# Mixture-of-experts stage: sorted rows loaded in ten transfers, 38 slots instead of 39, one wait fewer at slot groups

## The edit

The sorted rows are loaded by ten DMAs of four tiles, each with its own semaphore, and TensorE waits for those of a group only as it transposes it. VectorE's copy of all token numbers, which needs all ten, moves from ahead of the slot loop to its third turn. The number of slots is bounded with the seven real experts' padding in place of eight: 38 instead of 39. Rows of the empty expert, which are sorted last, can then lie beyond the last slot, so expert_y is filled with zeros by a new DMA in the delta rule, beside the fill of sorted_x. The last group has two slots, and it is transposed and copied with its own width. At the start of a group, from the second on, TensorE no longer waits for the down product of three slots before.

```diff
--- before.py
+++ after.py
@@ -475,6 +475,8 @@
                 sp.wait_ge(s_zero, 2)
                 sp.dma_start(rows[:, :, 0:P], bc(zero[:, :], 1, NSA)).then_inc(s_filled, 16)
                 sp.dma_start(rows[:, :, P], free[:, :], allow_slow_non_contiguous=True).then_inc(s_filled, 16)
+                sp.dma_start(g.expert_y[0:g.NT * P, :].rearrange("(n p) c -> p n c", p=P),
+                             bc(zero[:, :], 1, g.NT)).then_inc(s_filled, 16)
 
 
                 sp.wait_ge(s_w, M)
@@ -482,7 +484,7 @@
                 sp.wait_ge(s_xp, M)
                 sp.dma_start(g.x[:, :, :], g.x_dram.rearrange("b t c -> (b t) c").rearrange(
                     "(n p) c -> p n c", p=P)).then_inc(s_x, 16)
-                sp.wait_ge(s_filled, 32)
+                sp.wait_ge(s_filled, 48)
                 sp.wait_ge(s_x, 16)
 
             @block.tensor
@@ -1228,7 +1230,8 @@
     NX = E - 1
     HID = din["L0_ffn_ws_up"].shape[1]
     HC = HID // P
-    NS = (NT * P + E * (P - 1)) // P
+
+    NS = (NT * P + NX * (P - 1)) // P
     ALPHA = 2.0
     TB = T // P
     bank = g.bank
@@ -1267,7 +1270,8 @@
         s_wx = core.sem("M_experts_loaded")
         s_c, s_ex, s_sub, s_oh, s_cnt, s_dve, s_slot = (
             core.sem("R_" + n) for n in ("const", "exp", "sub", "onehot", "count", "dve", "slot"))
-        s_sc, s_ld = core.sem("X_scattered"), core.sem("X_sorted_loaded")
+        s_sc = core.sem("X_scattered")
+        s_ld = [core.sem(f"X_sorted_loaded{q}") for q in range(NG)]
         s_up, s_gt, s_silu, s_h, s_y, s_yadd = (core.sem("X_s_" + n) for n in ("up", "gate", "silu", "h", "y", "yadd"))
         s_xt, s_xe, s_eu, s_eg, s_es, s_eh, s_ey, s_ye, s_yo, s_su, s_sg = (
             core.sem("X_e_" + n) for n in ("xT", "xT_evac", "up", "gate", "silu", "hT", "y", "y_evac", "y_written",
@@ -1289,7 +1293,9 @@
                              din["L0_ffn_w_down"].rearrange("e (c p) n -> p (e c) n", p=P)).then_inc(s_wx, 16)
                 rot.load(sp)
                 sp.wait_ge(s_sc, 16 * NT)
-                sp.dma_start(xd[:, :, :], g.sorted_x.rearrange("(n p) c -> p n c", p=P)).then_inc(s_ld, 16)
+                for q in range(NG):
+                    sp.dma_start(xd[:, q * 4:(q + 1) * 4, :], g.sorted_x[q * 4 * P:(q + 1) * 4 * P, :].rearrange(
+                        "(n p) c -> p n c", p=P)).then_inc(s_ld[q], 16)
                 sp.wait_ge(s_yo, 16 * NS)
                 for b in range(B):
                     sp.dma_start(xn[:, b * TB:(b + 1) * TB, :], g.expert_y[b * T:(b + 1) * T, :].rearrange(
@@ -1370,13 +1376,13 @@
                 pe.wait_ge(s_h, FIRST * HC)
                 pe.wait_ge(s_yadd, FIRST)
                 pe.wait_ge(s_te, 1)
-                pe.wait_ge(s_ld, 16)
                 pe.wait_ge(s_wx, 48)
 
                 def x_columns(q):
                     if q >= 1:
                         pe.wait_ge(s_xe, q)
-                    for t in range(4):
+                    pe.wait_ge(s_ld[q], 16)
+                    for t in range(min(4, NS - 4 * q)):
                         tr = nc.tensor.transpose(bank(4)[:, t * P:(t + 1) * P], xd[:, q * 4 + t, 0:P], g.ident[:, :])
                     tr.then_inc(s_xt, 1)
 
@@ -1394,8 +1400,6 @@
                 experts_of = {}
                 for j in range(NS):
                     if j % 4 == 0 and j // 4 + 1 < NG:
-                        if j >= 4:
-                            pe.wait_ge(s_ey, j - 2)
                         x_columns(j // 4 + 1)
                     e = pe.value_load(tile_expert[0:1, j:j + 1], min_val=0, max_val=NX - 1)
                     experts_of[j] = e
@@ -1440,7 +1444,8 @@
                     act.wait_ge(s_xt, q + 1)
                     if q >= 2:
                         act.wait_ge(s_eg, (q - 1) * 4)
-                    nc.scalar.copy(xdT[:, q % 2, :], bank(4)).then_inc(s_xe, 1)
+                    w = min(4, NS - 4 * q) * P
+                    nc.scalar.copy(xdT[:, q % 2, 0:w], bank(4)[:, 0:w]).then_inc(s_xe, 1)
 
                 def y_evac(j):
                     act.wait_ge(s_ey, j + 1)
@@ -1576,8 +1581,6 @@
                 rot.angles(dve)
                 add_shared(FIRST - 1)
                 rot.tables(dve)
-                dve.wait_ge(s_ld, 16)
-                v.tensor_copy(token[:, :], xd[:, 0:NS, P]).then_inc(s_tok, 1)
 
                 def slot_weights(j):
                     e = dve.value_load(tile_expert[0:1, j:j + 1], min_val=0, max_val=NX - 1)
@@ -1590,6 +1593,10 @@
                 slot_weights(0)
                 slot_weights(1)
                 for j in range(NS):
+                    if j == 2:
+                        for q in range(NG):
+                            dve.wait_ge(s_ld[q], 16)
+                        v.tensor_copy(token[:, :], xd[:, 0:NS, P]).then_inc(s_tok, 1)
                     dve.wait_ge(s_es, j + 1)
                     dve.wait_ge(s_eu, j + 1)
                     if j >= 2:
```

## The program it belongs to

```python
x = x + attn0(layernorm(x))           # gated delta rule
x = x + moe(layernorm(x))             # below
x = x + attn1(layernorm(x))           # softmax attention
x = x + channel_mix(layernorm(x))

def moe(x, ...):                      # x [8, 512, 128], E = 8, TOPK = 2
    probs = softmax(x @ w_router)
    topk_vals, topk_idx = top_k(probs, TOPK)
    up   = einsum('btd,edh->ebth', x, w_up)            # 7 experts, hidden 512
    gate = silu(einsum('btd,edh->ebth', x, w_gate))
    exp_out = einsum('ebth,ehd->ebtd', up * gate, w_down)
    idx = topk_idx[..., 0]            # the best expert only; index 7 selects nothing
    sel = (idx[None] == arange(7)[:, None, None])
    out = ALPHA * topk_vals[..., 0:1] * einsum('ebt,ebtd->btd', sel, exp_out)
    shared = x @ ws_up * silu(x @ ws_gate) @ ws_down
    return out + shared
```

## Where the time went without the edit

| | |
|---|---|
| time, median of 3 runs | 899.82 us (898.64 to 903.94) |
| the profiled execution: its time, its span | 898.42 us, 896.7 us |
| busy over the span: PE, DVE, POOL, ACT | 652.5, 613.0, 431.9, 363.1 us |
| stretch 521 to 529 us: PE busy, granted clock | 0.00 us, 0.65 |
| stretch 529 to 537 us: PE busy, granted clock | 7.15 us, 0.50 |
| stretch 537 to 650 us: PE busy, granted clock | 110.52 us, 1.00 |
| load of the sorted rows (line 1292): issued at; 2580 KB, from issue to landing | 517.53 us; 11.4 us |
| loads of expert_y (line 1295): eight of 256 KB, median from issue to landing | 5.0 us |
| fill of sorted_x (line 476): issued at; 2560 KB, from issue to landing | 82.10 us; 17.6 us |

### Its profile

The page is one execution under the profiler, slowest core; times in us unless marked ns, Lnnn a source line. Parts: engine busy times, 40 slices in busy tenths (PEclk is TensorE's granted clock), DMA queues, the critical chain, the costliest instruction groups (busy, mean ns, idle before and its releaser), DMA issues. The chain is left out here.

```text
span 896.7 us, 10673 instructions
## 1 busy us (share of the span) xinstructions
PE 652.5 (73%) x3119; PEld 427.8 (48%) x3119; DVE 613.0 (68%) x1537; ACT 363.1 (40%) x758; POOL 431.9 (48%) x411
## 2 busy tenths in 40 slices
PE   4892743475467437536799959999976989999676
PEld 2340422342344224224656659999944544444355
DVE  5995779599999999982655433333376667667467
ACT  0775412132332233210832245555425146566474
POOL 1404447969879855602106702333340557676204
PEclk9996975786788768657879969999996999999969
DMA  4367700000000003003171140000030000000002
GB/s 110 76 153 140 55 1 0 0 0 1 1 0 1 0 0 95 1 0 82 48 255 44 54 121 19 26 24 23 28 97 10 1 0 1 1 1 1 1 4 90
DMA packets 44376, 35.11 MB, mean 39 GB/s; under 512 B 10128, under 2 KB 34864, under 8 KB 44320
## 3 DMA queue, kind: packets, MB, share of 16 engines
q1 hardware_dynamic: 42048, 29.77, 14.5%
q0 software_dynamic: 2272, 4.67, 1.6%
HBM read 16.11 MB, written 9.41 MB: 28 GB/s over the span
## 5 line engine op out<-in xcount | busy, mean ns | idle before, releaser
L525 PE MATMUL bank<-work,ident 128*128 128x512 f32 x128 | 75.3, 754 | 81.0 <-POOL work L459 72.8
L713 ACT ACTIVATE B_P<-B_S,B_Gam 128x64 f32<-128x64 f32 x128 | 52.6, 411 | 192.9 <-DVE B_S L901 185.9
L459 POOL TENSOR_TENSOR work<-B_S,q 128x1024 f32<-128x1024 f32 x28 | 72.3, 2627 | 40.6 <-issue 33.0
L525 PEld LDWEIGHTS bank<-work,ident 128*128 128x128 f32 x128 | 30.6, 247 | 120.5 <-POOL work L459 74.1
L1320 POOL DMA_INDIRECT expert_y<-X_xd,M_token x39 | 37.5, 961 | 97.2 <-ACT X_xd L1448 97.2
L1805 POOL TENSOR_TENSOR U_p<-U_p,U_sum 128x512 f32<-128x512 f32 x64 | 65.2, 1042 | 33.2 <-DVE U_sum L1875 33.1
L1597 DVE TENSOR_TENSOR X_eT<-X_sg,bank 128x512 f32<-128x512 f32 x39 | 26.8, 687 | 69.6 <-PE bank L1388 63.2
L901 DVE TENSOR_REDUCE B_S<-B_P 128x64 f32<-128x320 f32 x128 | 61.7, 482 | 4.3 <-DVE B_P L891 0.4
L1870 DVE TENSOR_REDUCE U_nmax<-bank 128x1 f32<-128x512 f32 x64 | 40.8, 681 | 31.5 <-PE bank L1751 31.2
L886 DVE TENSOR_REDUCE B_X<-B_P 128x32 f32<-128x288 f32 x128 | 57.8, 452 | 4.7
L891 DVE TENSOR_TENSOR B_P<-B_X,bank 128x256 f32<-128x256 f32 x128 | 53.7, 419 | 7.5 <-PE bank L513 3.6
(11 more groups left out here) (312 smaller groups left out, 1643.6 us busy)
## 6 DMA issues: line engine op xcount, KB each, us to landing
X_xd<-sorted_x SPq DMA_DIRECT2D x1, 2580.0 KB, 11.4
sorted_x<-B_zero SPq DMA_DIRECT2D x1, 2560.0 KB, 17.6
A_x<-in_L_attn_hidden SPq DMA_DIRECT2D x8, 256.0 KB, 4.5
q<-A_proj SPq DMA_DIRECT2D x8, 256.0 KB, 3.3
x<-A_proj SPq DMA_DIRECT2D x8, 256.0 KB, 4.0
v<-A_proj SPq DMA_DIRECT2D x8, 256.0 KB, 4.6
C_oT<-v SPq DMA_DIRECT2D x8, 256.0 KB, 5.0
work<-expert_y SPq DMA_DIRECT2D x8, 256.0 KB, 5.0
```

The costliest lines, as they stand in the source:

```text
L459: return eng.tensor_tensor(out[:, :, i, :, :], S[:, st:st + NB, :, :].rearrange("p n v k -> p k n v"), bc(q4[:, :, chunks(m), i], 3, D), A ...
L525: nc.tensor.matmul(bank(O_BANK), g.ident[:, :], ot[:, k * TC * D:(k + 1) * TC * D], start=(k == 0), stop=False)
L713: nc.scalar.activation(P2[:, n % 2, :, :, C].rearrange("p v k -> p (v k)"), S[:, n % SR, :, :].rearrange("p v k -> p (v k)"), ACT.Copy, sc ...
```

## Forecast, written ahead of the run

The prediction took TensorE to set the pace in the expert stage, gapless in the slot loop and idle before it for the one load. Gains of 5.0 + 2.7 + 4.2 = 11.9 us gave about 888 us, range 883.5 to 892.

## Measured

Change in run time: -1.6%.

The changed kernel takes 886.97 us (median of 4 runs, 885.95 to 888.34) where the kernel before took 901.88 us beside it (4 runs, 898.64 to 904.46). The ratio is 0.9842 with a 95% interval of 0.9816 to 0.9868: 1.6% faster, 11.9 to 16.6 us of 901.88.

A forecast was written before the change was run, and what follows sets the result against it.

The forecast's parts named there:

- The start of the loop: Ahead of the slot loop: first expert matmul near 526.9 instead of 531.91, VectorE's rotary tables ending last; 5.0 us earlier.
- The low clock: In the first slots of the loop: TensorE's low clock will probably remain; no gain was counted.
- One slot less: In the slot loop: one plain slot of 2.68 us fewer, worth 2.7 us.
- The wait at groups: Where a slot opens a group: gaps of 0.25 and 0.32 us around the transposes mostly go, 4.2 us at eight groups.
- The fill of zeros: On a queue that nothing waits for until hundreds of microseconds later: counted as nothing.
- The feared chain of ten transfers: Strongest way to be slower: transfers land serially, 5.0 us each, VectorE stands some 30 us in third slot; about 918 us.
- The serial tail: What follows the slots is serial, so the gains, 11.9 us in sum, should reach the kernel's end.

## Afterwards

### Why the prediction was right

The forecast was 888 us by three terms that add up to 11.9 us; measured were 886.97 us, and 14.9 us between the medians (11.9 to 16.6 by the interval of the ratio).

The main cause of the measured gain is that TensorE, which paces the slot loop, has about 13 us less to do or to wait for in the stretch from the load of the sorted rows to the end of the slots: 131.58 us before, 118.33 after in the traces. The three parts of the change, each made alone (the ten transfers with the later token copy, the wait at groups taken away, 38 slots with the fill), shorten this stretch by 5.23, 4.90 and 2.69 us, in sum 12.82, and their times fall by 0.62%, 0.51% and 0.40%, in sum 1.53%, where the whole change falls by 1.58%. In medians against 900.47 us (14 runs of the kernel before) they are 5.0, 4.8 and 3.0 us faster, in sum 12.8, and the whole change, though not timed beside those runs, 13.5. So the parts hardly interact, and the gain is that of this stage to within the scatter. The sum of 11.9 us was a little short of the 13.25 us that the stage gave in the traces; that 888 came within about 1 us of the median is in part luck, since the median of the kernel before was 899.82, 901.88 or 900.47 us by the runs that one takes.

- **The start of the loop, forecast 5.0 us earlier: 4.62.** The step was that, with the rows there earlier, VectorE's rotary tables would be what ends last. The trace shows it: TensorE waits 2.06 us for VectorE's copy of the first slot's weights, which follows the rotary tables after 1.05 us of loading a register (0.92 us in the estimate). The first transposes ran 4.5 us after the first issue, where the prediction took some four without a row for it; it did not matter, since they were no longer what ended last. With the ten transfers kept but the token copy put back ahead of the loop, the first expert matmul fell back from 9.76 to 13.38 us after the first issue and the kernel from a ratio of 0.984 to 0.990: the split needs the later copy. The later copy without the split was not run.
- **The low clock, said to remain: part of it went.** TensorE ran its first expert matmuls at the lower of its two levels (1.2 GHz, granted clock 0.50 from 529 to 537 us before) after 8.46 us without work. Before, the first three half-slots of eight matmuls took 5.2 us from start to start of the fourth (531.91 to 537.12); after, 4.1 us (529.30 to 533.38). About 0.4 us of that goes back, since the third slot then waits for its up weights, which VectorE copies behind its first product. With the transfers and the copy changed alone the loop got 0.56 us shorter. The sum held nothing for this.
- **One slot less, forecast 2.7 us: 2.69** with 38 slots and the fill alone.
- **The wait at groups, forecast "most of" 0.57 us at eight groups, 4.2 us: 4.90.** The slot that opens a group fell from 3.74 to 3.12 us, by 0.62, so all of both gaps went and 0.05 us more; the term was sized too small, the reason was right. With the wait alone removed it is also 3.12 us, so the gap behind the transposes, where the expert's number is loaded into a register, came with the wait. The likely reading is that, with no wait ahead of it, that load is done while the matmuls before it still run; the runs show only that the gaps went.
- **The fill of zeros, forecast to cost nothing: nothing clear of the scatter** in the delta rule where it runs. From the fill of sorted_x to the load of x the three traces with it take 264.80, 264.89 and 265.14 us, the three without it 264.17 to 264.94. The one fill takes 18.9 us to land, and the load of x that follows it is issued some 255 us later. But a later stretch is 1 us longer in each of the three traces with the fill (the last section has it), so that it costs nothing at all is not shown.
- **The feared chain of ten transfers did not form.** The way to be slower was that they land one after another, 5.0 us each, and VectorE stands some 30 us at the token copy. They were issued over 7.03 us and land in 5.2 us each (median); with the token copy put back ahead of the loop, it ran as soon as the last was there, 11.7 us after the first issue, and the single load had taken 11.4.
- **The serial tail, said to hand the gains on whole: mostly.** In the traces the end of the expert stage, behind the last slot, takes 42.97 us where it took 41.33. VectorE adds the experts' rows there, and in the changed kernel GpSimd's first product began 0.02 us ahead of VectorE's first add, before 0.65 us behind it:

The kernel before (timeline; VectorE's four adds, GpSimd's first product, the next matmul of the shared expert):

```profile
659.14 1.92 DVE L1605 SCALAR_TENSOR_TENSOR x<-work,M_weight,x 128x128 f32<-128x128 f32 x4
...
659.79 1.12 POOL L1327 TENSOR_TENSOR work<-work,M_weight 128x512 f32<-128x512 f32 x1 [8.98 <-DMA work<-expert_y]
...
662.87 1.13 PE L1361 MATMUL bank<-work 128*128 128x512 f32 x2 [1.56 <-DVE X_hT L1499]
```

The changed kernel:

```profile
647.89 1.04 POOL L1333 TENSOR_TENSOR work<-work,M_weight 128x512 f32<-128x512 f32 x1 [8.32 <-DMA work<-expert_y]
647.91 4.73 DVE L1612 SCALAR_TENSOR_TENSOR x<-work,M_weight,x 128x128 f32<-128x128 f32 x4
...
654.45 1.58 PE L1367 MATMUL bank<-work 128*128 128x512 f32 x2 [4.38 <-DVE X_hT L1504]
```

The same four adds take 1.92 us before and 4.73 after, and TensorE waits 4.38 us instead of 1.56 behind them. The Trainium skill, page "SBUF — State Buffer", section "Who interferes with whom", states that an instruction of VectorE with two inputs in SBUF contends with one of GpSimd that reads SBUF, and that the order of issue decides which of them is held up. The 1.92 and 4.73 us agree with it, and so do the last four adds, which run when GpSimd is done and take 1.13 us in both kernels.

All sixteen adds together take 8.61 us before and 10.18 after, and TensorE's last 32 matmuls of the shared expert start 22.67 us into this end of the stage before and 24.26 after: that is 1.59 of the 1.64 us. It is not the only way to lose them. With the token copy put back ahead of the loop the adds take 8.61 us and those matmuls start after 22.67 us, as in the kernel before, but they run at a granted clock of 0.69 in place of 1.00 and take 5.42 us instead of 3.84; that end of the stage takes 42.48 us. In all five traces of altered kernels it takes 42.48 to 43.07 us, so the 41.33 of the kernel before is the one that stands apart; whether its other runs had it was not traced.

What stays open: the difference of the medians (14.9 us) is larger than that of the traces (10.1 us of span). The traced execution of before was below all of its timed runs and that of after the slowest of its four. The runs' mean granted clocks go with this. The traced execution of before had 0.858, while 14 other runs of that kernel had 0.848 to 0.856, and the slowest of them, 904.98 us, had the 0.848; the traced execution of after had 0.854, its other three runs 0.858 to 0.860. Where single runs of the two kernels had the same mean clock they differ by 10.9 us (899.27 and 888.34 at 0.854) and 11.0 us (898.42 and 887.43 at 0.858). These are two pairs only, and what makes the clock differ from run to run was not traced. In the traces the changed kernel also reaches the expert stage 2.45 us later, 1.08 of it in the stretch shown in the last section.

### What to carry to other kernels

Where an engine waits for one large load, ask what else stands behind the same semaphore: here the split was worth most of its gain (3.6 of 4.6 us) only together with moving a copy on another engine that needed all of the data, to a point where its wait is covered. A semaphore wait in the middle of a TensorE stream that is satisfied as soon as the work ahead of it ends still costs, since the engine runs dry: 0.62 us each time here, more than the 0.42 us of the transposes' weight loads that it stood ahead of. Work that exists only for a bound (a slot that no expert can need) was worth its full 2.7 us here, where it lay on the pacing engine.

### What the runs showed of the hardware

A stretch that no part of the change touches, from the reload of the delta rule's output to the start of the expert stage, took 37.67, 37.67 and 37.73 us in the three traces without the fill and 38.65, 38.65 and 38.75 in the three with it. The windows view of the kernel before and of the changed one:

```profile
415.86:453.53 37.67, 25.83 (x160) 24.52 (x160) 17.23 (x88) 19.00 (x48) 10.19 (x9) 0.73 0.35 78
```

```profile
417.23:455.98 38.75, 27.77 (x160) 26.83 (x160) 17.20 (x88) 19.03 (x48) 10.19 (x9) 0.68 0.33 75
```

Both have 160 matmuls, with PE busy for 25.83 and 27.77 us at a granted clock of 0.73 and 0.68: the same work, with more of it at the lower clock level. The clock is 0.73 in all three traces without the fill and 0.68 in all three with it. The fill is the only part of the change that runs ahead of this stretch, so it is the first suspect, but it had landed some 300 us earlier; by what way it would lower the clock here no trace shows, and the fill alone was not run. It is worth 1 us against the change.
